# Expert tiles in a longer pipeline, and one scatter moved in the dispatch

### What does this kernel compute?

```python
x = _layernorm(x + attention(x))          # attention ends in its own layer norm
probs = softmax(x @ gate_w.T); top2_p, top2_i = top_k(probs, 2)
w = top2_p / sum(top2_p)
hh = gelu(einsum('nd,edf->nef', x, w1) + b1)      # D = 128, F = 256, E = 14
all_out = einsum('nef,efd->ned', hh, w2) + b2
moe = w[:, 0:1] * all_out[n, top2_i[:, 0]] + w[:, 1:2] * all_out[n, top2_i[:, 1]]
out = _layernorm(x + clip(x + moe, -100, 100))
```

### What does the change do?

Experts: SyncE reads one word per tile, which is the row itself, in place of a packed word per two tiles; it waits once per two tiles, and no more for the transpose but for the copy of the row numbers that follows it. Rows have 8 slots, the copies of expert weights 8, transposed rows 4, hidden values 5. Each layer has three PSUM banks, with both halves of the hidden values in one. Layer 2 comes one step later, as do bias and scatter. Dispatch: for t < 16 part_l is issued before the scatters of its unit; for t from 16 to 19 the second, third and fourth scatter come one unit later.

```diff
-    HR = 3
+    LR = 8
+    EX = 8
+    TR = 4
+    HR = 5
...
+        hidden = (S[0][:, 0:FC * P], S[0][:, 512:512 + FC * P], S[1][:, 0:FC * P])
+        result = (S[1][:, 512:512 + D], M[0][:, 0:D], M[1][:, 0:D])
...
-            for s in range(TILES + 5):
+            for s in range(TILES + 6):
...
+            if t >= B:
+                return {2: (0,), 4: (1,), 5: (2,), 6: (3,)}.get(u, ())
...
-                    wait_apart(sp, rows_turned, s - XR + 1, ids_copied)
-                    sp.dma_start(rows[:, q], sorted_rows[bass.ds(n * P, P)]).then_inc(rows_in[q], 16)
+                    if s % 2 == 0:
+                        wait_apart(sp, ids_copied, min(s + 1, TILES - 1) - LR + 1)
+                    sp.dma_start(rows[:, s % LR], sorted_rows[bass.ds(n, P)]).then_inc(rows_in[s % LR], 16)
...
+                    if u == (0 if early(t) else 3) and on(t):
+                        if t >= R:
+                            pool.wait_ge(stacked[r], stack_count(t - R))
+                        pool.wait_ge(m_split, t + 1)
+                        pool.tensor_tensor(part_l[:, r], rest[:, :, :], part_m[:, r], ALU.subtract).then_inc(l_split, 1)
                     for n in scatters(t, u) if on(t - 6) else ():
...
-                    if u == (0 if early(t) else 3) and on(t):
...
-                        pool.tensor_tensor(part_l[:, r], rest[:, :, :], part_m[:, r], ALU.subtract).then_inc(l_split, 1)
...
+                    act.wait_ge(h_ready, FC * (s - 1))
                     for f in range(FC):
-                        act.wait_ge(h_ready, FC * (s - 2) + f + 1)
...
-            dve.wait_ge(tile_parts, 2)
+            dve.tensor_scalar(block_row[:, :], G[0:1, P:P + LISTED], float(E * (REGION // P)), float(P), ALU.min,
+                              ALU.mult).then_inc(words_done, 1)
...
-                if is_tile(s - 5):
-                    dve.wait_ge(layer2_done, s - 4)
+                if is_tile(s - 6):
+                    dve.wait_ge(layer2_done, s - 5)
...
-                    after(pe, gelu_done, FC * (s - 3))
+                    after(pe, gelu_done, FC * (s - 4))
...
-                if is_tile(s - 4):
-                    pe.wait_ge(gelu_done, FC * (s - 3))
-
-                    after(pe, y_biased, s - 5)
+                if is_tile(s - 5):
+                    pe.wait_ge(gelu_done, FC * (s - 4))
+
+                    after(pe, y_biased, s - 7)
...
-            for c in range(2, NCH - 2):
+            for c in range(2, NCH - 3):
                 residual(acc[c][:, :], 2 * c, 2)
             pe.wait_ge(y_biased, TILES)
+            residual(acc[NCH - 3][:, :], 2 * (NCH - 3), 2)
```

More of the change, by code:

```diff
@@ L58, in transformer_layer @@
     assert E * PIECES <= P
-    HR = 3
+    LR = 8
+    EX = 8
+    TR = 4
+    HR = 5
     YR = 10
     EXPERT_BITS = 4
-    BLOCK_BITS = 10
     assert E <= 1 << EXPERT_BITS and EXPERT_BITS * XR <= 24
     assert 17 * (E - 1) < 1 << 8 and REGION // P == 33
-    assert REGION % P == 0 and E * (REGION // P) < 1 << BLOCK_BITS and XR % 2 == 0
+    assert REGION % P == 0 and E * REGION < 1 << 24 and XR % 2 == 0
     def on(s):
@@ L132, in transformer_layer @@
         expert_unit = sb("expert_unit", [1, XR])
-        block_unit = sb("block_unit", [1, 2])
         xin = sb("xin", [P, R, TT, D])
@@ L197, in transformer_layer @@
         expert_part = sb("expert_part", [1, LISTED])
-        block_part = sb("block_part", [1, LISTED])
         expert_sum = sb("expert_sum", [1, LISTED // XR])
-        block_sum = sb("block_sum", [1, LISTED // 2])
         expert_word = sb("expert_word", [1, LISTED // XR], I32)
-        block_word = sb("block_word", [1, LISTED // 2], I32)
+        block_row = sb("block_row", [1, LISTED], I32)
         CH = 2 * TT
@@ L212, in transformer_layer @@
         wgt = sb("wgt", [P, NT, 2])
[L214 to L217, removed]
+        assert PIECE <= LR + YR and EX * SIZE <= NP * 3 * T
+        tile_rows = sb("tile_rows", [P, LR + YR, ROW])
+        rows = tile_rows[:, 0:LR]
+        y_rows = tile_rows[:, LR:LR + YR]
         pad = tile_rows[:, 0:PIECE]
-        rows_t = sb("rows_t", [P, HR, P])
-        expert_now = probs[:, :, :].rearrange("p n q -> p (n q)")[:, 0:XR * SIZE].rearrange("p (s n) -> p s n", s=XR)
+        rows_t = sb("rows_t", [P, TR, P])
+        expert_now = probs[:, :, :].rearrange("p n q -> p (n q)")[:, 0:EX * SIZE].rearrange("p (s n) -> p s n", s=EX)
         hT = sb("hT", [P, HR, FC, P])
@@ L259, in transformer_layer @@
         top_i = M[0][:, T + TT * E:T + TT * E + TT * 8].bitcast(U32).rearrange("p (i k) -> p i k", i=TT)
-        hidden = [S[i // FC][:, (i % FC) * 512:(i % FC) * 512 + P] for i in range(2 * FC)]
+        hidden = (S[0][:, 0:FC * P], S[0][:, 512:512 + FC * P], S[1][:, 0:FC * P])
+        result = (S[1][:, 512:512 + D], M[0][:, 0:D], M[1][:, 0:D])
         wqk_in = sem("wqk_in")
@@ L269, in transformer_layer @@
         consts_v = sem("consts_v")
-        warmed = sem("warmed")
         consts_p = sem("consts_p")
@@ L345, in transformer_layer @@
         padded = sem("padded")
-        rows_in = [sem(f"rows_in{i}") for i in range(XR)]
+        rows_in = [sem(f"rows_in{i}") for i in range(LR)]
         sent = [sem(f"sent{i}") for i in range(YR)]
@@ L442, in scatters @@
         def scatters(t, u):
-            return {3: (0,), 4: (1,), 5: (2,), 6: (3,)}.get(u, ()) if t >= B + 4 else {2: (0,), 3: (1,), 4: (2,), 5: (3,)}.get(u, ())
+            if t >= B + 4:
+                return {3: (0,), 4: (1,), 5: (2,), 6: (3,)}.get(u, ())
+            if t >= B:
+                return {2: (0,), 4: (1,), 5: (2,), 6: (3,)}.get(u, ())
+            return {2: (0,), 3: (1,), 4: (2,), 5: (3,)}.get(u, ())
         def experts_of(eng, turn):
@@ L537, in _, with first_row @@
             run(sp, body)
[L539 to L546, removed]
+            sp.wait_ge(words_done, 1)
+            def first_row(s):
+                return sp.value_load(block_row[0:1, bass.ds(s, 1)]).with_bounds(min_val=0, max_val=E * REGION)
+            first_rows = [first_row(s) for s in range(XR)]
             def load_rows(s, q, turn):
                 if is_tile(s):
[L550 to L553, removed]
+                    n = first_rows[s] if s < XR else first_row(s)
                     if s == 0:
@@ L701, in body @@
                                                     pad[0:E * PIECES].rearrange("p j d -> p (j d)"), None).then_inc(pieces_sent, 16)
-                    if u == (0 if early(t) else 3) and on(t):
-                        if t >= R:
-                            pool.wait_ge(stacked[r], stack_count(t - R))
-                        pool.wait_ge(m_split, t + 1)
-                        pool.tensor_tensor(part_l[:, r], rest[:, :, :], part_m[:, r], ALU.subtract).then_inc(l_split, 1)
                     if u == 3 and t == 0:
@@ L725, in send @@
             def send(s, q, turn):
-                if is_tile(s - 5):
-                    slot = (s - 5) % YR
-                    pool.wait_ge(y_biased, s - 4)
+                if is_tile(s - 6):
+                    slot = (s - 6) % YR
+                    pool.wait_ge(y_biased, s - 5)
                     pool.indirect_dma_start(results, bass.IndirectOffsetOnAxis(ap=y_rows[:, slot, D:ROW].bitcast(U32), axis=0),
@@ L764, in _ @@
             act.wait_ge(consts, 4)
-            act.activation(warm[:, :], minus_half[:, 0:1], ACT.Exp).then_inc(warmed, 1)
+            act.activation(warm[:, :], minus_half[:, 0:1], ACT.Exp)
             def body(t, r, lap):
@@ L856, in _ @@
             act.activation(exp2[:, :], diff[:, :], ACT.Exp).then_inc(exp2_done, 1)
-            act.activation(warm[:, :], minus_half[:, 0:1], ACT.Gelu).then_inc(warmed, 1)
+            act.activation(warm[:, :], minus_half[:, 0:1], ACT.Gelu)
             def layers(s, q, turn):
@@ L862, in layers @@
                     act.wait_ge(rows_turned, s + 1)
-                    after(act, h_ready, FC * (s - HR + 1))
-                    act.copy(rows_t[:, s % HR], (G, O)[s % 2][:, 0:P]).then_inc(rows_copied, 1)
+                    after(act, h_ready, FC * (s - TR + 1))
+                    act.copy(rows_t[:, s % TR], (G, O)[s % 2][:, 0:P]).then_inc(rows_copied, 1)
                 if is_tile(s - 2):
                     after(act, layer2_done, s - 2 - HR + 1)
+                    act.wait_ge(h_ready, FC * (s - 1))
                     for f in range(FC):
-                        act.wait_ge(h_ready, FC * (s - 2) + f + 1)
-                        act.activation(hT[:, (s - 2) % HR, f], hidden[s % 2 * FC + f], ACT.Gelu,
-                                       bias=expert_now[:, (s - 2) % XR, AT_B1 + f:AT_B1 + f + 1]).then_inc(gelu_done, 1)
+                        act.activation(hT[:, (s - 2) % HR, f], hidden[(s - 2) % 3][:, f * P:f * P + P], ACT.Gelu,
+                                       bias=expert_now[:, (s - 2) % EX, AT_B1 + f:AT_B1 + f + 1]).then_inc(gelu_done, 1)
                 n = s - XR
@@ L906, in negate @@
```

(48 more changed lines are left out.)

### Where does the old version spend its time?

The page is one execution under the profiler, slowest core; times in us unless marked ns, Lnnn a source line. Parts: engine busy times, 40 slices in busy tenths (PEclk is TensorE's granted clock), DMA queues, the critical chain, the costliest instruction groups (busy, mean ns, idle before and its releaser), DMA issues. The chain is left out here.

```text
span 455.7 us, 12846 instructions
## 1 busy us (share of the span) xinstructions
PE 358.4 (79%) x4156; PEld 259.8 (57%) x4156; DVE 310.0 (68%) x963; ACT 280.6 (62%) x685; POOL 301.3 (66%) x480
## 2 busy tenths in 40 slices
PE   5457998989898999899887975318998899887960
PEld 3234556556555555556555553207998788773960
DVE  6745677797789778877977735354776667650496
ACT  2115668777767786777666673216997898760064
POOL 7412446777877787778767787752777777775281
PEclk9658999999999999999999887556998999998795
DMA  4422233443443334433421040033333333320853
GB/s 132 120 71 71 70 98 87 119 111 103 114 117 111 103 103 123 112 111 96 114 79 56 25 73 12 23 118 79 104 102 96 93 106 94 97 63 23 259 158 116
DMA packets 72974, 44.02 MB, mean 97 GB/s; under 512 B 13233, under 2 KB 68931, under 8 KB 72796
## 3 DMA queue, kind: packets, MB, share of 16 engines
q1 hardware_dynamic: 66650, 33.11, 27.4%
q0 software_dynamic: 4640, 9.36, 6.2%
q10 hardware_dynamic: 1618, 0.73, 0.7%
HBM read 18.54 MB, written 12.36 MB: 68 GB/s over the span
## 5 line engine op out<-in xcount | busy, mean ns | idle before, releaser
L1014 DVE TENSOR_REDUCE row_max<-M 128x4 f32<-128x1024 f32 (+1 forms) x96 | 117.1, 1220 | 30.0 <-PE M L1339 28.9
L775 ACT ACTIVATE probs<-S 128x768 f32<-128x768 f32 x128 | 102.4, 816 | 44.0 <-PE S L1308 29.8
L730 POOL DMA_INDIRECT results<-tile_rows x77 | 79.0, 1026 | 33.6 <-issue 20.4
L695 POOL DMA_INDIRECT sorted_rows<-x,row_no x64 | 65.5, 1024 | 34.2 <-DVE row_no L1046 22.6
L1333 PE MATMUL M<-k_stack,q_stack 64*128 64x128 bf16 (+1 forms) x512 | 39.8, 257 | 31.4 <-DVE row_max L1014 29.2
L1199 DVE COPY probs<-experts 128x642 f32 x77 | 47.1, 613 | 23.8 <-DVE tile_rows L1208 21.6
L668 POOL TENSOR_SCALAR_AFFINE_SELECT probs<-probs 128x256 f32<-128x256 f32 x128 | 49.2, 409 | 16.1 <-ACT probs L775 15.7
L1534 PE MATMUL M<-probs,hT 128*128 128x128 f32 x308 | 51.6, 291 | 9.7 <-DVE tile_rows L1208 7.9
L1358 PE MATMUL O<-probs,diag 128*32 128x256 f32 (+1 forms) x1024 | 56.5, 340 | 0.3 <-DVE row_chosen L1059 0.3
L871 ACT ACTIVATE hT<-S,probs 128x128 f32<-128x128 f32 x154 | 48.8, 364 | 3.2 <-PE S L1527 2.0
L1534 PEld LDWEIGHTS M<-probs,hT 128*128 128x128 f32 x308 | 41.3, 195 | 15.7 <-issue 9.5
(11 more groups left out here) (218 smaller groups left out, 720.5 us busy)
## 6 DMA issues: line engine op xcount, KB each, us to landing
q_stack<-diag SPq DMA_DIRECT2D x96, 64.0 KB
k_stack<-diag SPq DMA_DIRECT2D x85, 64.0 KB
tile_rows<-sorted_rows SPq DMA_DIRECT2D x77, 64.5 KB, 1.9
experts<-in_L_ffn_w_dram SPq DMA_DIRECT2D x28, 128.0 KB, 2.2
xin<-in_L_attn_target_dram SPq DMA_DIRECT2D x16, 128.0 KB, 3.1
xres<-in_L_attn_target_dram SPq DMA_DIRECT2D x16, 128.0 KB
out_dram<-probs SPq DMA_DIRECT2D x8, 256.0 KB, 2.3
q_stack<-results SPq DMA_DIRECT2D x7, 256.0 KB, 3.2
```

Source lines behind the costliest of these rows:

```text
L695: pool.indirect_dma_start(sorted_rows, bass.IndirectOffsetOnAxis(ap=row_no[:, q * 2 * TT + n:q * 2 * TT + n + 1], axis=0), x2[:, q, n % 2, ...
L730: pool.indirect_dma_start(results, bass.IndirectOffsetOnAxis(ap=y_rows[:, slot, D:ROW].bitcast(U32), axis=0), y_rows[:, slot, 0:D], None, ...
L775: act.activation(probs[:, n].rearrange("p (a q) -> p a q", a=2), S[n % 2][:, :].rearrange("p (a q) -> p a q", a=2)[:, :, 0:T + P], ACT.Exp ...
L1014: dve.tensor_reduce(row_max[:, (r - 2) % R, :, g0:g0 + ng, half], M_both[:, :].rearrange("p (a h k) -> p a h k", a=2, h=ng), X, ALU.max).t ...
```

### How long did it take before?

| | |
|---|---|
| time before | 459.02 us, median of 3 (456.65 to 459.70) |
| the profiled execution | 457.48 us, span 455.7 us, mean granted clock 0.902 |
| busy of the span | TensorE 358.4 us, VectorE 310.0, GpSimd 301.3, ScalarE 280.6 |
| costliest on GpSimd | scatters of results 79.0 us (77), dispatch scatters 65.5 us (64) |
| part_l on GpSimd | 18.5 us (16) |
| copies of an expert's weights on VectorE | 47.1 us (77) |

### What happened to the run time?

Slower: a run takes 0.54% more time than it did.

| | before | after |
|---|---|---|
| device time, median of 26 executions each | 457.70 us (456.10 to 459.99) | 460.16 us (457.48 to 462.36) |
| ratio, after to before | | 1.0054, 95% interval 1.0037 to 1.0071 |
| the profiled execution: time, span, mean clock | 457.48, 455.7, 0.902 | 463.79, 462.0, 0.896 |

The change makes the kernel slower by about 2.5 us (460.16 - 457.70). The profiled execution after the change is slower than the median by 3.6 us (463.79 - 460.16). So its trace is not read for the total but for what repeats in every step.

What follows compares the result with a forecast made beforehand. GpSimd's scatters were taken to bound the expert stage, a fixed queue after the first result. Sum: 459.0 + 1.0 (first result) + 2.0 (part_l move) - 1.0 (last attention steps) = 461.0 us, range 456.0 to 465.0.

Steps and rivals of the forecast that it cites:

- part_l waits for part_m, the second scatter then delays the norm: Attention: GpSimd idles until part_m is ready, the scatter delays norm and x; about 0.4 us per step, +4 us over ten.
- Half of these 4 us is absorbed by loose engines: Attention, ten steps: loose engines were expected to absorb half of the +4 us, leaving +2 us.
- The last attention steps give back 1.0 us: Attention steps without part_l: the scatter leaves the front of the norm, which it held about 1.0 us in the last: -1.0 us.
- The first result goes out 1.0 us later: Expert stage start: the first tile's layer 2 stands behind one more transpose and layer 1; charged 1.0 us.
- Deeper rings and lighter row words bring nothing in the steady part: Expert stage: more slots, PSUM banks and simpler row addresses feed engines already ahead of GpSimd, at 1.33 us per tile; no gain.
- The strongest way to the other side: Whole kernel: delayed x free, earlier norm gains 2.0 us, deeper buffers 3.0 us, first result +1.0 us: 455.0 us; no separate chance.

### Why the forecast of a small loss held, and which terms were off

The forecast was 2.0 us more than 459.0 us, and a time within 1% of that before as the likeliest; measured were 460.16 us against 457.70 us, 2.5 us more. The main cause of the loss is the move of part_l ahead of the second scatter in the ten attention steps 6 to 15. With that move alone the kernel took 460.93 us against 457.85 us, ratio 1.0065 (1.0041 to 1.0090); the whole change has 1.0054 (1.0037 to 1.0071). With the move kept but the second to fourth scatter one unit later, so that the second stands behind the norm, the ratio was 1.0004 (0.9984 to 1.0024). The expert part alone gave 0.9999 and the later scatters of steps 16 to 19 alone gave 0.9998, each with an interval of about 0.2% to either side. A part of the loss under about 0.9 us could hide in either.

1. *part_l waits for part_m, the second scatter then delays the norm.* Right. From the third of the ten steps on GpSimd idles 1.32 us before part_l, part_l starts 2.41 us after the first scatter as it did before, and ScalarE waits 0.95 us for centre, the term of the norm that x needs. The forecast took 0.6 us of slack, between the end of x and its transpose on TensorE, off a delay of about 1.0 us and charged 0.4 us per step. With the move alone TensorE stood still for 0.40 to 0.43 us for x in nine of the ten steps, and the step went from 15.38 to 15.78 us with the whole change. GpSimd runs its list in order, as these traces show: it idled 1.32 us for part_l although the second scatter, which had followed the first after 0.3 us before the change, stood behind it. With the move alone, the norm's moments were ready at 197.27 us, before that scatter began at 197.49, and still the norm came behind it, at 198.51. The Trainium skill, page "PSUM — Partial Sum Buffer", section "Engine vs sequencer instructions", calls the queues of ScalarE, VectorE and GpSimd strict FIFO; the traces agree for GpSimd.

2. *Half of these 4 us is absorbed by loose engines, so +2 us.* This step failed as a mechanism. Inside the ten steps nothing absorbs the delay, since every step repeats it at the same place: they took 157.84 us in place of 153.94 us, +3.90 us, and +3.85 us with the move alone. Halving had no row behind it. The device times are smaller: 3.0 us for the move alone (1.9 to 4.1 by the interval), and 2.5 us for the whole change (1.7 to 3.3), which excludes the full 3.9 us. Something outside these steps gave back about 1.4 us on the average of the executions, or the ten steps cost less in them than in the two profiled ones; which of the two is open.

3. *The last attention steps give back 1.0 us, since the norm of the last one leaves the shadow of a scatter.* The mechanism was right: with the later scatters alone that norm began 1.46 us after the first scatter in place of 2.45 us, and step 19 was 0.9 us shorter. But the sum looked at one step only. Behind the norm of step 17 there is now one scatter more, and the next norm came 0.8 us later than in a trace with the old order at the same clock. The later scatters alone took 457.82 against 457.85 us, ratio 0.9998 (0.9981 to 1.0015): about zero, where -1.0 us was charged.

4. *The first result goes out 1.0 us later, as layer 2 waits a step.* Over-sized in the kernel with the expert part alone, which shows 6.75 against 6.68 us from the first transpose to the first result; in the trace of the whole change it is 7.50 us, 0.8 us more. Where layer 2 comes at the old place (the kernel before, the move alone, the second scatter behind the norm, the later scatters alone) the rise came 4.9 to 5.7 us after the first transpose and the first result 6.6 to 6.8 us after it. So the term lies between 0.1 and 0.8 us in the traces, and a late rise of the clock goes with the larger one. That the clock is the reason is argued and was not isolated. The Trainium skill, page "TensorE: Matmul & The Clock Gate", Part 1, says that the point of the rise varies by about half a microsecond to either side from run to run; the traces agree that it varies, by more than that: 4.7 to 6.6 us over six kernels.

5. *Deeper rings and lighter row words bring nothing in the steady part, since GpSimd's scatters set the pace.* Right: from the first scatter of results to the last, 77 scatters kept GpSimd busy 79.01 us of 102.18 us with the expert part alone, and 79.01 of 102.19 us before. VectorE's waits for a free result slot grew from 8.6 to 27.8 us with the whole change, while those for a free slot for expert weights fell from 21.6 to 4.7 us. The forecast took about 1.0 us of TensorE work per tile; it was busy 1.2 us per tile before (92.48 us for 77), still under GpSimd's 1.33 us. The simpler row addresses brought nothing either: from the end of the last dispatch scatter to the first transpose it was 3.85 us with the expert part alone and 3.79 us before.

The third term was charged about 1 us too low and the fourth 0.2 to 0.9 us too high, so these two errors mostly cancel. The second was too low, by 1.9 us by the steps of the trace and by 1.0 us by the device time of the move alone. That the forecast of +2.0 us lies near the measured +2.5 us is therefore right in its largest mechanism and partly luck in its size. The strongest way to the other side was that the delayed x costs nothing, the last steps pay 2 us and deeper buffers shorten the scatters by 3 us; none of the three came true.

### What carries over to other kernels?

In an engine's in-order list, moving an operation forward gains nothing while it waits for its input. Look at when that input is ready, and then at what now stands behind the wait and ahead of the next critical operation. Here 1.32 us of idling was free, and 1 us of scatter behind it cost 0.40 us per step. Take the slack that a row shows off such a delay, and do not halve the rest without a row: in the steady steps here it was there in full each time. Deeper rings of buffers upstream of the queue that set the pace only changed where the other engines waited.

### What did the runs show of the hardware beyond that?

Two kernels with the same order of scatters from step 16 on took 68.54 us (before) and 66.24 us (second scatter behind the norm in the steps up to 15) from the first scatter of step 16 to the last dispatch scatter. Windows of these stretches differ in the granted clock, which is the third number from the end. Before, and then the other:

```profile
250.00:262.00 12.00, 11.54 (x159) 6.95 (x157) 8.66 (x26) 7.31 (x15) 8.47 (x15) 0.86 0.08 24
262.00:275.00 13.00, 10.39 (x130) 6.47 (x124) 5.66 (x30) 8.99 (x16) 11.29 (x22) 0.83 0.36 64
```

```profile
250.00:262.00 12.00, 10.16 (x157) 6.28 (x157) 9.57 (x26) 7.59 (x15) 8.55 (x15) 1.00 0.13 39
262.00:275.00 13.00, 10.36 (x152) 6.29 (x146) 6.13 (x33) 9.69 (x19) 11.28 (x22) 0.93 0.36 65
```

With 159 and 157 matmuls in the first window TensorE needs 11.54 against 10.16 us. The windows do not begin at quite the same point of the step (step 17 begins at 250.88 and at 252.42 us), so this is a rough comparison. The same stretch took 66.26 us with part_l moved alone and 67.82 us with the expert part alone. So it varies by about 2 us between traces, and the clock granted as attention thins out goes with it. The two short ones both have part_l moved in the steps before, and a part of that in the difference is not excluded.

The first scatter of step 6 came anywhere from 81.98 to 84.60 us in the six traces, too, which no edit here explains. The spans of single traces can therefore not settle a change of 2 us. Step lengths can: eight of the ten repeat to 0.01 us, at 15.38 us before and at 15.78 to 15.79 us after the change; the others are the first and one later step of 15.67 us before, and the first two after.
